# The low part of the third expert weight matrix: from GpSimd to VectorE, and a last output pass over 128 instead of 64 partitions

**Trace summary.** One profiled execution on the slowest core, in us unless ns is written; L12 is line 12 of the kernel. 1 busy time (PEld: TensorE's weight loads), 2 busy tenths in 40 slices (PEclk: granted clock), 3 DMA queues, 4 the chain that ended last, 5 costly groups with the idle time before them and its releaser, 6 DMA issues. The chain is left out here.

```text
span 2463.8 us, 46626 instructions
## 1 busy us (share of the span) xinstructions
PE 2011.3 (82%) x11608; PEld 1660.2 (67%) x11608; DVE 1723.3 (70%) x4626; ACT 1028.1 (42%) x2218; POOL 1420.8 (58%) x1318
## 2 busy tenths in 40 slices
PE   5999668999998898988896893003999999999993
PEld 4888546666666666666664672003999999999993
DVE  4888668878887877887875776113777777777772
ACT  3555223333333333333332332212665666566562
POOL 1333167777777777777772442771565565565652
PEclk9999868888888888888887655556999999999996
DMA  6222356667666766666673551225776776776765
GB/s 197 90 88 88 100 159 195 194 195 195 194 194 192 197 193 192 192 195 195 195 194 117 165 167 57 103 92 183 202 221 197 209 216 198 213 212 195 219 205 172
DMA packets 250851, 429.50 MB, mean 174 GB/s; under 512 B 48136, under 2 KB 170864, under 8 KB 250568
## 3 DMA queue, kind: packets, MB, share of 16 engines
q1 hardware_dynamic: 183960, 264.90, 33.7%
q0 software_dynamic: 66864, 164.30, 25.8%
HBM read 355.94 MB, written 79.84 MB: 177 GB/s over the span
## 5 line engine op out<-in xcount | busy, mean ns | idle before, releaser
L609 POOL DMA_INDIRECT edge_G<-node_table,edge_idx x784 | 748.9, 955 | 279.7 <-issue 240.6
L873 PE MATMUL edge_O<-edge_G,edge_oh 128*128 128x264 f32 x1568 | 471.6, 463 | 0.0
L873 PEld LDWEIGHTS edge_O<-edge_G,edge_oh 128*128 128x128 f32 x1568 | 353.2, 232 | 74.7 <-issue 0.5
L1572 POOL TENSOR_TENSOR ffn_w_low<-ffn_w_whole,ffn_w_high 128x1536 fp32r<-128x1536 f32 x55 | 192.1, 3493 | 311.7 <-ACT ffn_w_high L1754 311.7
L837 PE MATMUL edge_R<-edge_erw,edge_oht 128*128 128x32 f32 x1582 | 225.2, 299 | 88.4 <-ACT edge_oht L772 88.0
L837 PEld LDWEIGHTS edge_R<-edge_erw,edge_oht 128*128 128x128 f32 x1582 | 217.3, 219 | 110.3 <-issue 74.9
L799 ACT ACTIVATE edge_weights<-edge_q 128x56 f32<-128x56 f32 x112 | 24.8, 221 | 616.4 <-DVE edge_q L702 616.4
L1588 POOL DMA_INDIRECT running_output<-ffn_y,ffn_tags x108 | 231.2, 2141 | 26.9 <-issue 24.9
L1754 ACT ACTIVATE ffn_w_high<-ffn_w_whole 128x1408 fp32r<-128x1408 f32 x165 | 232.9, 1411 | 3.3 <-DMA ffn_w_whole<-in_w13T 2.5
L717 DVE TENSOR_TENSOR edge_G<-edge_G,edge_weights 128x1792 f32<-128x1792 f32 x112 | 225.5, 2014 | 0.2 <-ACT edge_weights L799 0.2
L1644 DVE TENSOR_TENSOR ffn_w_low<-ffn_w_whole,ffn_w_high 128x1408 fp32r<-128x1408 f32 x110 | 194.4, 1767 | 29.4 <-ACT ffn_w_high L1754 28.6
(11 more groups left out here) (322 smaller groups left out, 5794.3 us busy)
## 6 DMA issues: line engine op xcount, KB each, us to landing
ffn_w_whole<-in_w13T SPq DMA_DIRECT2D x112, 704.0 KB, 5.8
edge_dstb<-in_dst_cols SPq DMA_DIRECT2D x114, 448.0 KB
ffn_w_whole<-in_w2T SPq DMA_DIRECT2D x56, 768.0 KB, 6.5
aggregate<-edge_osum SPq DMA_DIRECT2D x112, 132.0 KB
ffn_xr<-rows_by_expert SPq DMA_DIRECT2D x56, 258.0 KB, 2.7
edge_G<-node_table,edge_idx POOLq DMA_INDIRECT x784
node_table<-proj_proj POOLq DMA_DIRECT2D x50, 144.0 KB, 2.1
aggregate<-zeros SPq DMA_DIRECT2D x1, 6600.0 KB
```

The lines of the kernel that those rows point to most:

```text
L609: pool.indirect_dma_start(G[:, b, t, :], None, table, bass.IndirectOffsetOnAxis(idx[:, b, t:t + 1], 0)).then_inc(gathered[b], 16)
L873: pe.matmul(pO[c][:, 0:AGG], oh[:, c, t, :], G[:, b, t, 0:AGG], start=(t == 0), stop=False)
L1572: pool.tensor_tensor(w_low[2][:, b, :, :], w_whole[2][:, b, :, :], w_high[2][:, b, :, :].bitcast(F32), ALU.subtract).then_inc(w_low_ok[2], 1)
```

**Timings so far.**

| what | value |
|---|---|
| time, median of 3 runs | 2473.95 us (2473.81 to 2475.96) |
| profiled execution: its own time, its span | 2465.42 us, 2463.8 us |
| busy over the span: TensorE, VectorE, ScalarE, GpSimd | 82%, 70%, 42%, 58% |
| granted clock of TensorE in the last 13 of the 40 slices, in tenths | 6 in the first and the last, 9 between |
| one block in the expert stage: from one start of the chain's step L1696 to the next | 2010.39 to 2023.66 us |
| scatters of the outputs (GpSimd, L1588), two for each block | 108, so 54 blocks |
| subtraction of w_low on GpSimd, 1,536 elements: count, mean | 55, 3493 ns |
| subtractions of w_low on VectorE, 1,408 elements: count, mean | 110, 1767 ns |
| two of them, one after the other: the one in group 1 and the one in group 0 | 1.63 us and 1.92 us |
| VectorE waiting for ScalarE between 1800 and 2400 us: before L1695 and L1691 | 29.9 and 29.8 us, 45 times each |
| TensorE's weight load waiting for VectorE, L1696, between 1800 and 2400 us | 14.7 us, 45 times |

**Reference program.**

```python
# x: [6250, 256], 8 experts of 682 hidden units, each node goes to its 2 best experts
xn = _layernorm(x, axis=-1)
x = x + graph_attention(xn, ...) + linear_attention(xn, ...)
flat = _layernorm(x, axis=-1)
probs = softmax(flat @ router_w.T)
gates = ...                                   # the two largest, normalised
h1 = jnp.einsum('nc,ehc->neh', flat, w1)
h3 = jnp.einsum('nc,ehc->neh', flat, w3)
h = silu(h1) * h3
y = jnp.einsum('neh,ech->nec', h, w2)
out = x + jnp.einsum('ne,nec->nc', gates, y)
```

**Modification.** GpSimd no longer makes the low part of w2. VectorE makes it, after the tags of group 2, in the same order for every block, and once ahead of the loop. The third pass of the rest now runs over all 128 partitions: to the product of `h_high`'s rest with `w_low`'s rest it adds that of the rest's low part with `w_low`'s second copy. GpSimd keeps the scatters of the outputs.

```diff
--- before.py
+++ after.py
@@ -1566,19 +1566,11 @@
             pool.iota(blk_i[:, :], [[1, ENTRIES]], base=0, channel_multiplier=0).then_inc(counted, 1)
             pool.iota(filler[:, :, DIM:DIM + 1].bitcast(I32), [[P, TB], [0, 1]], base=NP, channel_multiplier=1).then_inc(counted, 1)
 
-            def low_output_weights(i, b):
-
-                pool.wait_ge(w_high_ok[2], 2 * i + b + 1)
-                pool.tensor_tensor(w_low[2][:, b, :, :], w_whole[2][:, b, :, :], w_high[2][:, b, :, :].bitcast(F32),
-                                   ALU.subtract).then_inc(w_low_ok[2], 1)
-
-            low_output_weights(0, 0)
             filled, last_turn = filled_turns(pool)
 
             @turns_until(pool, filled, TURNS)
             def _(i):
                 for b in range(2):
-                    low_output_weights(*following(i, b))
                     pool.wait_ge(y_ok[b], TB * i + TB)
                     hold(pool)
                     pool.wait_ge(stored[1 - b], 16 * TB * (i + b))
@@ -1665,7 +1657,7 @@
 
             low_rows(0, 0)
             keep_tags(0, 0)
-            for j in range(2):
+            for j in range(3):
                 low_weights(0, 0, j)
 
             @turns_until(dve, filled, TURNS)
@@ -1700,8 +1692,7 @@
                             low_rows(*after)
                         if g == 2:
                             keep_tags(*after)
-                        else:
-                            low_weights(*after, g)
+                        low_weights(*after, g)
             gated_rows(last_turn, 1)
 
         @block.sync
@@ -1832,7 +1823,7 @@
                     if g == 2:
 
                         pe.matmul(py[tt][:, 0:DIM], h_high[:, g, 1, columns], w_high[2][:, b, HC, :], start=False, stop=False)
-                        last = pe.matmul(py[tt][:, 0:DIM], h_high[0:REST, g, 1, columns], w_low[2][0:REST, b, HC, :], start=False, stop=True)
+                        last = pe.matmul(py[tt][:, 0:DIM], h_high[:, g, 1, columns], w_low[2][:, b, HC, :], start=False, stop=True)
                 last.then_inc(used[g], 1)
 
             transposes(0, 0)
```

**Outcome.** The edit cost 1.5% of the run time.

The changed kernel takes 2509.97 us (median of 4 runs, 2507.65 to 2513.77), the kernel before 2473.88 us (4 runs): a ratio of 1.0149, 95% interval 1.0135 to 1.0163. It is 36 us slower; 2515 us were forecast, in a range of 2488 to 2538.

What follows compares the result with a forecast made beforehand. The prediction took a chain of waits through TensorE, ScalarE and VectorE to bound the expert stage, with VectorE setting the order after the change. Blocks grow 0.78 us, 54 of them 42 us: 2515 us, range 2488 to 2538.

Steps and rivals of the forecast that it cites:

- The move's first effect: VectorE, expert stage: the moved subtraction takes 1.78 us, starts 0.3 us into a 0.79 us gap; next product 1.3 us later.
- What comes back: First weights' subtraction on VectorE, freed of GpSimd: 1.63 instead of 1.92 us; next product near 1990.8 instead of 1990.04, block +0.78 us.
- GpSimd's side effect: First weights' low part on VectorE: without GpSimd's subtraction it takes 1.63 instead of 1.92 us.
- TensorE's part in the change: TensorE's last outputs and middle hidden products: the wider pass saves 0.56 us a block, swallowed because VectorE sets the order.
- TensorE's part by itself: Same TensorE stretch, wider pass alone: 0.56 us a block on the chain, some 30 us over 54 blocks.
- The strongest way to the other side: VectorE's idle time absorbs the subtraction, its other operations shorten, TensorE's 0.56 us come through: about 2445 us; chance of faster 0.10.

**Why the prediction was right.**

**The main cause.** The changed kernel is 36 us slower (2473.88 to 2509.97 us) because VectorE's fixed order of operations, with its short waits for ScalarE's copies, sets the length of a block in the expert stage, and the change puts one more operation of 1.76 us into that order. Between 1800 and 2400 us of the changed kernel VectorE was busy for 481.6 us and waited for ScalarE for another 114.3 us. A block went from 13.27 to 13.96 us, and 54 blocks make 37 us. With the new operation cut from 1,536 to 768 elements (0.96 us) and nothing else changed, the block took 13.17 us and the kernel 2469.02 us: 0.80 us less of the operation were 0.79 us less of the block. (Below that it isn't one for one any more: cut to 0.17 us, the operation leaves a wait for ScalarE of 0.32 us, and the block takes 12.69 us.) On GpSimd the same subtraction took 3.49 us and, but for a side effect of 0.3 us a block, held nothing up.

**The move's first effect, foreseen.** The prediction said that VectorE had only 0.79 us of idle time at the place where the subtraction goes, that it could start only 0.3 us into it, and that the next product would start 1.3 us later. It started 1.30 us later, counted from the operation before the gap. The operation was put at 1.78 us, scaled from a neighbour of 1,408 elements; it took 1.76, and the product started 0.03 us behind its end.

**What comes back, foreseen, its size put slightly too low.** The prediction let the shift of 1.3 us shrink to 0.78 us by the second product, because the first weights' subtraction no longer meets GpSimd's (1.63 instead of 1.92 us) and the product follows it without the idle time of 0.23 us. The shift shrank to 0.68 us. The missing 0.1 us is the step from that subtraction to the product, put at 1.6 us or more and measured as 1.54: the product started 0.08 us before the listed end of the subtraction (2013.69 against 2013.77 us). 54 times 0.1 us is about the 5 us between 2515 and 2510.

**GpSimd's side effect was real.** With the subtraction of w2 left out on both engines and the 128-partition pass in place, the kernel took 2442.89 us; with the same pass and GpSimd still subtracting, 2456.51 us. The first weights' subtraction on VectorE took 1.62 and 1.93 us in the two. A scatter of GpSimd runs beside it as well, but isn't what lengthens it: in the changed kernel the subtraction that had a scatter starting inside it (2151.80 us) took 1.63 us. The Trainium skill, page "SBUF — State Buffer", section "Who interferes with whom", says that VectorE operations with both inputs in SBUF contend with GpSimd's reads of SBUF, and that the order of issue decides who waits. By that rule VectorE, whose subtraction starts while GpSimd's still runs, has to wait. The trace agrees that it is VectorE that loses: GpSimd's subtraction had 0.43 us to run when VectorE's started (1988.32 against 1987.89 us in the kernel before), and VectorE's took 0.3 us longer.

**TensorE's part in the change, right.** The prediction let TensorE's saving of 0.56 us a block, from the wider pass, vanish in the changed kernel, since VectorE sets the order there. TensorE's steps around the narrow pass did fall from 0.20 and 0.31 to 0.12 and 0.11 us, and its wait for VectorE in front of a block's last outputs rose from 0.33 to 1.25 us a block. With the subtraction moved and the narrow pass kept, most blocks took the same 13.97 us as in the changed kernel. The kernel took 2519.09 us all the same, some 9 us more than the changed one. Its profiled execution took 3 us more, and its trace has five blocks, each 0.84 us longer, in which TensorE's granted clock fell to 0.51 for some 3.4 us; the rest of the 9 us is open.

**TensorE's part by itself, wrong.** The prediction said that the wide pass alone would bring some 30 us, 0.56 us for each block, since the chain of waits ran through that stretch of TensorE. It brought 15 us (2471.66 to 2456.51 us), 0.29 us a block. The step that failed, in a term that the sum didn't use, is the one from "lies on the chain" to "comes through whole". The chain shows which wait ended last, not by how much. VectorE had stood idle for only 0.23 us in front of the product that it released, the second of a block; once TensorE came 0.56 us earlier, that product waited for the end of VectorE's own subtraction, and the subtraction waited 0.56 us for ScalarE's copy. The 0.23 us stood in the brackets of that product in the rows read before the forecast, and were not used for this step. It did no harm to the forecast, which did not count those 30 us.

**The strongest way to the other side did not come.** A gain would have needed VectorE's idle time to take in the subtraction. It took in less than a third of it: VectorE gave up a wait of 0.79 us in front of the first product, kept a wait of 0.30 us there, so that 0.49 of the 1.76 us were absorbed. A second wait, of 0.48 us for TensorE's last outputs, went too, but a new one of 0.55 us for ScalarE's copy of the first weights came in its place, since that copy follows the delayed product. Nor did VectorE's other operations get shorter without GpSimd's subtraction, but for the one of the first weights (0.3 us).

**What to carry to other kernels.**

Before work is moved to an engine, walk through one period of its order and write down each gap with what ends it: only the part of a gap that lies behind the operation's own input counts, and what follows may get new waits through the other engine. Here an engine that was busy 70% of the time, but exchanged its results with a second engine, absorbed only 0.49 of 1.76 us at that place. When the chain of waits passes through an engine that is made faster, look at the idle time in front of the operation that it releases, and at what that operation would wait for next: here the idle time was 0.23 us, and 0.29 of 0.56 us came through.

**What the runs showed of the hardware that was not expected.**

A pass over 64 partitions between passes over 128 is dearer than a full one: 0.20 us before it and 0.31 us behind it, against 0.12 and 0.11 us. The Trainium skill, page "TensorEngine Tiling (Array Packing)", section "Key Properties", says that changing the tiling mode drains TensorE; the trace is in keeping with that, but no run here shows whether it is a drain.

TensorE's granted clock fell to 0.51 (1.2 GHz) for some 3.4 us in five blocks of the kernel that had the move and the narrow pass. In one of them (2048.45 to 2054 us) TensorE had been idle for 0.88 us before the last outputs and had then run the narrow passes with their gaps; the clock fell from 1.00 to 0.51 right behind them, while TensorE was at work. In the changed kernel, which has more idle time there but no such gaps, a stretch of 600 us shows a granted clock of 1.00, and so does one of the kernel before, which has the gaps but little idle time. The other 48 blocks had the same passes and kept the time of the changed kernel's, so what brings the clock down in one block and not in the next isn't shown.

GpSimd's scatters take longer where they start inside VectorE's subtraction. In one block of the changed kernel the first scatter starts at 2012.05 us, 0.1 us before the subtraction for the first weights (2012.15 us), and takes 1.56 us. Where it started later than the subtraction, it took longer (timeline of the changed kernel, GpSimd and VectorE):

```profile
2151.80 1.63 DVE L1636 TENSOR_TENSOR ffn_w_low<-ffn_w_whole,ffn_w_high 128x1408 fp32r<-128x1408 f32 x1 [0.56 <-ACT ffn_w_high L1745]
...
2152.42 2.44 POOL L1580 DMA_INDIRECT running_output<-ffn_y,ffn_tags  x1 [11.36 <-issue]
```

It ended at 2154.86 us, 1.43 us after the subtraction's end. In the kernel before, the first scatter of one block started at 1988.47 us, within the subtraction that ran to 1989.81, took 2.77 us and ended at 1991.24 us, again 1.43 us after it. All 53 scatters of that kernel that started inside this subtraction ended 1.42 to 1.50 us after it, and the 55 others took 1.55 to 1.57 us. In the changed kernel VectorE lost nothing by it (1.63 us); in the kernel before, the same subtraction also met GpSimd's, so the two can't be told apart there.
